# A row buffer behind the shared experts' buffers, waits by bank, and the order of layer 1's first moments

## The diff under test

`ex` moves from the region of the routed tiles, where it lay over `hT_lo`, to behind the last buffer of the shared experts. SyncE's loads no longer wait for the last addition to `resid`. TensorE's first turns wait for the last use of banks 2 and 3 (`hid`), and only its first routed down matmul waits for `resid`. ScalarE waits for the last shared down matmul. In layer 1, the first two rows' moments are ended before the first addition of the next routed rows.

```diff
@@ buffers of the shared experts
                     sw2_lo = sb("sw2_lo", [P, NS, KI, D], F32R, at=s_)
+                    ex = sb("ex", [P, 2, D], at=s_)
@@ buffers of the routed tiles
-                ex = sb("ex", [P, 2, D], at=e_)
@@ SyncE
             sp.wait_ge(scattered, 16 * TOP * SEQ)
-            sp.wait_ge(S["resid"], G * NS * GS)
@@ TensorE
             skewed(pe, shared_step, G, 1, 1)
-            pe.wait_ge(S["resid"], G * NS * GS)
+            pe.wait_ge(S["hid"], G * NS * KI)
@@ TensorE, tile_down
+                    if j == 0:
+                        pe.wait_ge(S["resid"], G * NS * GS)
@@ ScalarE
-            act.wait_ge(S["resid"], G * NS * GS)
+            act.wait_ge(S["down_psum"], G * NS * 2)
             skewed(act, tile_step, NT, 3, 2)
@@ VectorE, layer 1, step
                     moments(s + 4, b)
-                    routed_add(s + 5, 1 - b, 0)
+                    if s >= -2:
+                        routed_add(s + 5, 1 - b, 0)
                     seen(dve, a["moments"], s + 4, 1, 2)
                     moments_end(s + 4, b)
+                    if s < -2:
+                        routed_add(s + 5, 1 - b, 0)
                     routed_add(s + 5, 1 - b, 1)
```

## What the kernel has to compute

```python
def _L0_ffn_ref(x, gate_w, gate_bias, w1, w3, w2, sw1, sw3, sw2):
    ...
    scores = jax.nn.softmax((xt @ gate_w.T).astype(jnp.float32), axis=-1)
    _, idx = jax.lax.top_k(scores + gate_bias, TOPK)
    weights = jnp.take_along_axis(scores, idx, axis=1).astype(x.dtype)
    y = jnp.zeros_like(xt)
    for e in range(N_EXPERTS):
        gate_e = jnp.sum(jnp.where(idx == e, weights, 0.0), axis=1)
        h = jax.nn.silu(xt @ w1[e].T) * (xt @ w3[e].T)
        y = y + gate_e[:, None] * (h @ w2[e].T)
    z = jax.nn.silu(xt @ sw1.T) * (xt @ sw3.T) @ sw2.T
    return (y + z).reshape(shape)

h = h + _L0_ffn_ref(_layernorm(h, axis=-1), ...)
h = h + _L1_attn_ref(_layernorm(h, axis=-1), ...)
```

## Baseline

| what | value |
|---|---|
| time, median of 3 runs | 1286.0 us (1284.66 to 1286.0) |
| time of the profiled execution | 1285.41 us |
| its span | 1283.4 us |
| TensorE matmul busy | 1170.1 us, 91% |
| VectorE busy | 874.9 us, 68% |
| ScalarE busy | 693.0 us, 54% |
| GpSimd busy | 452.0 us, 35% |
| routed tiles, first load issued to last matmul | 609.9 to 815.7 us |

### Profiler output for the unedited kernel

The page is one execution under the profiler, slowest core; times in us unless marked ns, Lnnn a source line. Parts: engine busy times, 40 slices in busy tenths (PEclk is TensorE's granted clock), DMA queues, the critical chain, the costliest instruction groups (busy, mean ns, idle before and its releaser), DMA issues.

```text
span 1283.4 us, 27171 instructions
## 1 busy us (share of the span) xinstructions
PE 1170.1 (91%) x10082; PEld 909.4 (71%) x10098; DVE 874.9 (68%) x1603; ACT 693.0 (54%) x1322; POOL 452.0 (35%) x587
## 2 busy tenths in 40 slices
PE   7999968999999979999899999579999999978887
PEld 4566546777777458888688888468888888745565
DVE  1441216899998484555456555469999999769997
ACT  2122317889887323234544444247777777666664
POOL 0100012233321117744400000356565564256674
PEclk9899988999999999999899999779999999999999
DMA  7333134445661014210233333211111100000011
GB/s 258 115 115 111 74 117 151 166 136 171 201 215 30 2 50 148 103 63 1 71 100 99 99 97 99 72 30 32 34 29 32 35 26 19 2 5 30 30 34 38
DMA packets 64334, 103.93 MB, mean 81 GB/s; under 512 B 9104, under 2 KB 47680, under 8 KB 63696
## 3 DMA queue, kind: packets, MB, share of 16 engines
q1 hardware_dynamic: 50800, 58.14, 13.7%
q0 software_dynamic: 13408, 44.05, 10.7%
HBM read 60.22 MB, written 41.94 MB: 80 GB/s over the span
## 4 chain that ended last, share of the span: by engine, by line
PE 70%; POOL 8%; issue 7%; ACT 6%; DVE 5%; DMA 2%; SPq 2%; POOLq 0%; ACTq 0%; DVEq 0%
PE banks L825 7%; PE banks L833 5%; PE banks L783 5%; PE banks L854 4%; PE banks L867 4%; PE banks L657 4%; PE banks L648 3%; PE banks L1003 3%; POOL fpq L604 3%; PE banks L1005 3%; PE banks L1004 3%; PE banks L842 2%; PE banks L680 2%; PE banks L934 2%; PE banks L933 2%
## 5 line engine op out<-in xcount | busy, mean ns | idle before, releaser
L1510 DVE TENSOR_REDUCE rmax<-banks 128x16 f32<-128x2048 f32 x64 | 146.6, 2291 | 58.3 <-PE banks L783 57.6
L825 PE MATMUL banks<-ident,prob 128*128 128x128 f32 x1024 | 139.0, 279 | 15.4 <-ACT prob L1153 11.8
L1153 ACT COPY prob<-banks 128x512 f32<-128x512 f32 x256 | 137.8, 592 | 18.9 <-PE banks L825 18.3
L1517 DVE TENSOR_TENSOR prob<-banks,rmax 128x2048 f32<-128x2048 f32 x64 | 146.4, 2287 | 1.1
L513 POOL DMA_INDIRECT yrow<-placed_y,place x64 | 63.3, 989 | 208.4 <-DMA placed_y<-ey 192.5
L1180 ACT ACTIVATE prob<-prob 128x2048 f32<-128x2048 f32 x64 | 122.7, 1917 | 19.0 <-DVE prob L1517 18.9
L825 PEld LDWEIGHTS banks<-ident,prob 128*128 128x128 f32 x1024 | 111.8, 141 | 29.4 <-ACT prob L1153 18.9
L560 POOL DMA_INDIRECT placed_x<-mxn,place x64 | 63.9, 998 | 46.2 <-DVE tile_expert L1692 27.0
L466 POOL DMA_INDIRECT record<-qkv_table,idx x32 | 30.5, 953 | 139.6 <-PE banks L854 126.1
L498 POOL TENSOR_SCALAR k_pair<-kv,minus_z,half_s 128x256 f32<-128x256 f32 x64 | 38.4, 606 | 112.2 <-DVE kv L1536 112.2
L783 PE MATMUL banks<-k_pair,qT 32*128 32x256 f32 x1024 | 73.1, 404 | 0.0
(11 more groups left out here) (232 smaller groups left out, 3026.9 us busy)
## 6 DMA issues: line engine op xcount, KB each, us to landing
placed_x<-zeros SPq DMA_DIRECT2D x8, 1152.0 KB
ex<-placed_x SPq DMA_DIRECT2D x72, 128.0 KB, 2.1
placed_y<-ey SPq DMA_DIRECT2D x72, 128.0 KB, 1.7
qkv_table<-trec SPq DMA_DIRECT2D x16, 512.0 KB, 2.6
w_sb<-in_w SPq DMA_DIRECT2D x10, 512.0 KB, 5.2
wst<-in_w_gu POOLq DMA_DIRECT2D x4, 1024.0 KB, 6.0
out<-resid SPq DMA_DIRECT2D x32, 128.0 KB, 1.7
w_sb<-in_w SPq DMA_DIRECT2D x10, 256.0 KB, 4.4
```

The costliest lines, as they stand in the source:

```text
L825: mm = pe.transpose(PS[:, 4 + r % 2, c * P:(c + 1) * P], prob[:, b, 4 * r + c, :], ident[:])
L1153: nc.scalar.copy(prob[:, b, 4 * r:4 * r + 4, :].rearrange("p a n -> p (a n)"), PS[:, 4 + r % 2, :]).then_inc(a["pT"], 1)
L1510: dve.tensor_reduce(rmax[:], sc, AX.X, ALU.max).then_inc(a["rmax"], 1)
L1517: dve.tensor_tensor(prob[:, b], sc, spread(rmax[:], P), ALU.subtract).then_inc(a["shifted"], 1)
```

## A guess before measuring

TensorE was taken as the engine everything needs, idle 3.05 us at the seam, with ScalarE next. From 1286.0 us, less 1.9 at the copy and less about 1 for the clock, came 1283.1 us, range 1280.8 to 1285.5.

## On the chip

Run time stayed within half a per cent, down by 0.27%.

| | before | with the change |
|---|---|---|
| median of 16 runs each | 1284.93 us | 1281.59 us |
| range | 1280.75 to 1286.62 us | 1278.31 to 1283.17 us |
| span of the profiled execution | 1283.4 us | 1278.7 us |

The ratio is 0.9973, with a 95% interval of 0.9963 to 0.9983: 3.5 us faster (0.0027 of 1284.93), between 2.2 and 4.8.

A forecast was written before the change was run, and what follows sets the result against it.

The forecast's parts named there:

- The first turn follows the last shared matmul at once: Seam of shared experts and routed tiles: with an early load the turn follows at about 609.0, not 612.04; gain under 3.05 us.
- ScalarE's two casts limit the gain to 1.9 us at the copy: At the seam: ScalarE, released some 0.8 us earlier, ends its casts at 610.6 and copies at once, 1.9 us gained.
- VectorE's and GpSimd's work on weights has slack: At the seam: the work of VectorE and GpSimd on weights has slack; no size given.
- The clock may add 2 us, of which half was counted: After the seam: a half clock from about 613.7 to 620.5 shortens or vanishes, estimated 2 us more, half of it counted.
- the two cases named: TensorE's clock after the seam: it stays up, or returns to full sooner; either was estimated at 2 us more.
- Behind the seam TensorE is full, so the gain is kept: After the thin stretch at the seam: TensorE is full, so what is gained is kept; no size of its own.
- Layer 1's moments bring nothing: Start of layer 1: no gain, as row 0's reciprocal root at 826.15 follows GpSimd's gather issue (825.20 plus 0.94) without idle.
- The slower way, a half clock for as long again,: After the seam: 6.8 us at half clock again cost 3.4, less 1.9, so 1287.5 us; chance of slower 0.05.

## Review

### Why the prediction was right

The prediction was 1283.1 us against 1286.0 before, 2.9 us faster; measured are 1281.59 us and a ratio of 0.9973, 3.5 us faster with an interval from 2.2 to 4.8.

The main cause of the outcome: the first row tile's load no longer waits for the last shared addition, so its data lies there when the last shared down matmul ends, and the routed tiles start earlier. The first routed down matmul starts 11.40 us after the last shared one ends (that end is the seam), where it started 14.49 us after it. These 3.09 us are 0.24% of the time. Of them, 1.89 us come from the earlier start of the first tile, and 1.20 us from a shorter stretch at half clock. The forecast gain of 2.9 us had the first of these parts right; the second came out near its size by luck, as told under the clock.

- **The first turn follows the last shared matmul at once.** It does: no idle before it, in place of 3.05 us for a DMA that loads the tile. With the load moved alone, TensorE still waited 0.85 us for VectorE's last addition.
- **ScalarE's two casts limit the gain to 1.9 us at the copy.** Right: ScalarE starts its weight casts 0.80 us sooner and copies the turned tile 1.50 us after the seam in place of 3.50, so 2.00 us. The first routed up matmul gains the same 2.00 us. The load alone gave 1.21 us there, and 2.19 of the 3.09 us in all; the rest came with the earlier releases of ScalarE and TensorE, by the trace with ScalarE's.
- **VectorE's and GpSimd's work on weights has slack.** The traces bear this out: in the changed kernel no matmul of the routed tiles waits for either's work on weights. The profile names GpSimd at one gap of 0.69 us, ahead of the first routed up matmul, but those weights were ready over 20 us before.
- **The clock may add 2 us, of which half was counted.** One of the two cases named, that the clock returns sooner, happened, but it wasn't worth the 2 us put on it. That 1.20 us lie near the 1 us in the sum is luck: half was taken for the chance, and not because a shorter stretch brings half. The granted clock still fell to half (1.2 GHz), 4.4 us after the last shared down matmul, a stretch in which TensorE was busy for 1.5; it came back to full (2.4 GHz) after 3.4 us and not after 6.8. That was worth 1.20 us: when extra matmuls in TensorE's idle time, whose result nobody reads, kept the clock at 1.00 in both kernels, the distance between them was 1.89 us and not 3.09. The 2 us hold for a clock that stays up: the change with such matmuls was 3.99 us ahead of the kernel before (14.49 less 10.50), 2.1 more than the 1.9. The Trainium skill says in "TensorE: Matmul & The Clock Gate", Part 1, that "the default state is throttled, and activity releases the throttle". The traces agree: the half clock came after this seam in all four kernels in which TensorE was left thinly used there (busy for 1.5 of 4.4 us in the changed one), and in neither of the two in which extra matmuls kept it busy, where the granted clock was 1.00 throughout.
- **Behind the seam TensorE is full, so the gain is kept.** From the first routed down matmul to the end of the last it took 192.24 us before (623.48 to 815.72) and 192.30 after (618.14 to 810.44), and was busy for 189 of these us or more. That the two agree to 0.1 us is partly chance: in the four other kernels, with the same work, this stretch took 191.70 to 193.80 us.
- **Layer 1's moments bring nothing.** Their variance is ready 1.4 us sooner, and the reciprocal root of row 0 starts 7.53 us after the first gather issue in both kernels, since GpSimd issues gathers until then. With the old order of these moments put back, the kernel took 0.9977 of the time before, against 0.9973 with the new one, a difference far within the noise.
- **The slower way, a half clock for as long again,** did not come: no kernel with the early load was at half for more than 3.4 us here. Its price was too high: 6.8 us at half were put at 3.4 us, and measured were 2.10 us, by which extra matmuls brought the first routed down matmul of the kernel before forward.

The forecast started from 1286.0 us, the median of 3 runs; over 16 runs the kernel before took 1284.93. So 1.1 of the 1.5 us by which the time came out lower than forecast lie in the starting value, and not in the change.

### What to carry to other kernels

At the seam of two stages, look for a buffer of the new stage that lies over one of the old stage: its load waits for the last reader there, and a wait on "all is done" makes the other engines wait with it. Once the load is early, ask which engine's list comes next; here ScalarE's two casts stood ahead of the copy, and waiting for the matmul and not for the addition behind it gave a further 0.8 to 0.9 us. Work that is ready earlier is worth nothing if the engine that takes it up is busy with its own list, as GpSimd was with its gather issues.

### What the runs showed of the hardware

This seam cost twice: by the idle time and by the half clock after it. Extra matmuls in idle time, 30 in the kernel before, took 2.10 us off the start of the first routed down matmul although they compute nothing. The stretch at half clock lasted 3.4 us in all three profiled kernels with the early load and open gaps, and 6.8 us in the one profiled execution of the kernel before. The mean granted clock of many runs, 0.9706 in the kernel before and 0.9720 in two kernels with the early load, fits this difference; that it is so in each execution isn't shown.

Where nothing was changed, executions differ as much as the change is worth. From the first gather of routed rows to the end of the span it took 464.8 us before (1283.4 less 818.62), 465.4 with the change (1278.7 less 813.34) and 462.1 with the old order put back (1279.0 less 816.91), 3.3 us apart between two kernels of nearly the same code. A difference of two spans is no measure of a change of this size; distances within the trace and many timed runs are.
